# Two visits of scores ahead of the sums, in the first stage of an attention and FFN kernel

## What was changed

The order of TensorE's instructions in the loop of visits is changed; no other engine's program and no buffer is. Before, visit i's sums had the scores of visit i+1 ahead of them. Now this holds for visits 0 to 2; ahead of the sums of visit 3 stand the scores of visits 4 and 5, and from there on ahead of the sums of visit i stand the scores of visit i+2. The "scores" 24 and 25, behind the last visit, are the two S projections of the core's own tokens: the first moves from ahead of the sums of visit 23 to ahead of those of visit 22, the second from behind the last sums and Hadamard products to ahead of the sums of visit 23.

```diff
+TWO_AHEAD = 3
...
             warm_up()
             first_scores()
+            def scores(i):
+
+                if i < VISITS:
+                    pre_scores(i)
+                else:
+
+                    transposed("S", 0, i - VISITS)
+
             for i in range(VISITS):
-                if i + 1 < VISITS:
-                    pre_scores(i + 1)
-                else:
-
-                    transposed("S", 0, 0)
+                if i <= TWO_AHEAD:
+                    scores(i + 1)
+                if i >= TWO_AHEAD:
+                    scores(i + 2)
                 for sl in had_slice(i, LEVELS + 1):
                     hadamard(sl, 0)
                     hadamard(sl, 1)
...
                 for sl in had_slice(i, LEVELS + 1):
                     hadamard(sl, 2)
                     hadamard(sl, 3)
-            transposed("S", 0, 1)
             pe.wait_ge(pre_summed, VISITS)
```

## The computation

```python
s = clip(x @ Ws, -32, 32)                    # (T, 16*64)
z = cumlogsumexp(s, axis=time)
p = exp(s - z); g = exp(z_before - z)
hk = hk * g + k[:, None] * p[None, :]        # scanned over time
ok = q @ hk; pv = softmax(ok)
hv = hv * g + p[:, None] * v[None, :]        # scanned over time
o = pv @ hv
x = layernorm(x + (rmsnorm(o) * silu(x @ Wg)) @ Wo)
x = layernorm(x + fwht(silu(x @ W1.T) * (x @ W3.T)) @ W2.T)
```

## Where the time went without the edit

| what | value |
|---|---|
| time, median of 3 runs | 656.36 us (656.23 to 666.15) |
| the profiled execution, its own time | 661.84 us |
| span of its slowest core (core 3) | 660.0 us |
| TensorE busy in the span | 628.8 us (95%) |
| VectorE busy | 421.0 us (64%) |
| ScalarE busy | 257.9 us (39%) |
| GpSimd busy | 263.0 us (40%) |
| granted TensorE clock, by core | 0.960 to 0.988 of full speed |

### One profiled run, no edit

One profiled execution on the slowest core, in us unless ns is written; L12 is line 12 of the kernel. 1 busy time (PEld: TensorE's weight loads), 2 busy tenths in 40 slices (PEclk: granted clock), 3 DMA queues, 4 the chain that ended last, 5 costly groups with the idle time before them and its releaser, 6 DMA issues.

```text
span 660.0 us, 8354 instructions; the slowest of 8 cores (652.5 to 660.0 us)
## 1 busy us (share of the span) xinstructions
PE 628.8 (95%) x3236; PEld 519.8 (79%) x3236; DVE 421.0 (64%) x634; ACT 257.9 (39%) x428; POOL 263.0 (40%) x173
## 2 busy tenths in 40 slices
PE   7879999998999999999999999999989899999996
PEld 4658678786788877888788887888867888888885
DVE  4778989888864767367783677836689651232335
ACT  5344543343622542435424354243534241333211
POOL 2845644334500432354623546235442643444200
PEclk8888998999989999999999999999998889899999
DMA  8523433230250112102131021311112433330001
GB/s 232 194 102 122 120 134 96 96 95 33 64 192 1 64 65 65 37 29 63 35 96 34 31 60 37 96 32 33 58 41 65 129 95 97 95 96 32 1 1 64
DMA packets 22135, 50.02 MB, mean 76 GB/s; under 512 B 1744, under 2 KB 10064, under 8 KB 21456
## 3 DMA queue, kind: packets, MB, share of 16 engines
q1 hardware_dynamic: 13264, 41.10, 20.3%
q10 hardware_dynamic: 8832, 8.39, 4.0%
HBM read 44.24 MB, written 5.24 MB: 75 GB/s over the span
## 4 chain that ended last, share of the span: by engine, by line
PE 68%; DVE 19%; issue 5%; ACT 5%; DMA 3%; SPq 0%; DVEq 0%
PE bank L56 11%; PE bank L58 10%; PE bank L57 10%; DVE proj L748 6%; PE bank L1237 3%; PE bk_ov L1274 2%; PE bk_ok L1392 2%; PE bk_ab L56 2%; PE bank L1242 2%; PE bk_ab L57 2%; PE bk_ab L58 2%; DVE part_lo L781 2%; ACT part_hi L565 1%; DMA proj<-w2t 1%; PE bk_u L58 1%
## 5 line engine op out<-in xcount | busy, mean ns | idle before, releaser
L477 POOL TENSOR_TENSOR pack_lo<-stage,pack_hi 128x1024 fp32r<-128x1024 f32 (+1 forms) x67 | 163.2, 2452 | 207.5 <-ACT pack_hi L528 207.4
L528 ACT ACTIVATE pack_hi<-stage 128x1024 fp32r<-128x1024 f32 x68 | 68.7, 1044 | 11.0 <-PE bk_ov L58 8.3
L748 DVE TENSOR_TENSOR proj<-proj 128x1024 f32<-128x1024 f32 x32 | 63.2, 1977 | 3.7 <-DMA proj<-w2t 3.7
L56 PE MATMUL bank<-pack_hi,x_hi 128*128 128x512 f32 x124 | 52.5, 424 | 0.0
L58 PE MATMUL bank<-pack_hi,x_lo 128*128 128x512 f32 x124 | 48.9, 394 | 0.0
L56 PE MATMUL bank<-x_hi,pack_hi 128*128 128x512 f32 x120 | 48.8, 407 | 0.0
L57 PE MATMUL bank<-pack_lo,x_hi 128*128 128x512 f32 x124 | 48.6, 392 | 0.0
L57 PE MATMUL bank<-x_lo,pack_hi 128*128 128x512 f32 x120 | 48.4, 403 | 0.0
L58 PE MATMUL bank<-x_hi,pack_lo 128*128 128x512 f32 x120 | 48.3, 403 | 0.0
L56 PE MATMUL bank<-ws_hi,pack_hi 128*128 128x512 f32 x88 | 35.1, 399 | 0.5 <-POOL pack_lo L477 0.5
L58 PE MATMUL bank<-ws_hi,pack_lo 128*128 128x512 f32 x88 | 34.8, 396 | 0.0
(11 more groups left out here) (308 smaller groups left out, 1710.2 us busy)
## 6 DMA issues: line engine op xcount, KB each, us to landing
stage<-w SPq DMA_DIRECT2D x16, 512.0 KB, 4.2
stage<-wkv SPq DMA_DIRECT2D x12, 512.0 KB, 3.8
stage<-x_pre SPq DMA_DIRECT2D x11, 512.0 KB, 3.6
proj<-w2t ACTq DMA_DIRECT2D x4, 1024.0 KB, 6.0
w2f<-rows ACTq DMA_DIRECT2D x4, 1024.0 KB, 5.7
stage<-wg SPq DMA_DIRECT2D x8, 512.0 KB, 3.4
stage<-wo SPq DMA_DIRECT2D x8, 512.0 KB, 4.0
stage<-w2f SPq DMA_DIRECT2D x8, 512.0 KB, 4.1
```

What stands on the lines that cost most here:

```text
L56: pe.matmul(out, a_hi, b_hi, start=(start and n == 0), stop=False)
L477: pool.tensor_tensor(lo[:, at], stage_of(name)[0][:, at], hi[:, at], ALU.subtract).then_inc(pack_ready, 1)
L528: act.activation(parts(name)[0][:, span(name)], raw[:, span(name)], ACT.Copy).then_inc(pack_hi_ready, 1)
L748: dve.tensor_tensor(dst[:, :, e], src[:, :, 0], src[:, :, 1], ALU.subtract if e else ALU.add)\
```

## Forecast, written ahead of the run

VectorE was taken to set the first stage's pace. KV packs 1.5 us earlier plus 0.8 us that K had lagged them let K start 2.3 us earlier, carried to the end by a busy TensorE: 654.0 us, range 651.0 to 657.2.

## On the chip

About level: a run takes 0.43% less time than it did.

The changed kernel takes 653.15 us (median), the kernel before 656.23 us in the same comparison: 3.1 us less, a ratio of 0.9957 with a 95% interval of 0.9945 to 0.9969. The interval allows a gain of 2.0 to 3.6 us. On the chips of the later runs some cores were granted a mean clock of 0.89 to 0.95 and set the time, so from there only cores granted 0.97 or more from 100 to 170 us are compared ("cores with a full clock"), and spans only on a die whose four cores had a mean clock of 0.97 or more ("the undisturbed die").

What follows compares the result with a forecast made beforehand.

Steps and rivals of the forecast that it cites:

- the sum of 2.3 us: Start of the K projections: 1.5 us from earlier KV packs plus 0.8 us K had lagged them, carried to the end.
- VectorE sets the pace, TensorE merely fills its waits: First stage: VectorE, busy 34.86 of 39 us, is the limit; TensorE fills some waits with one more score product.
- The one wait of VectorE for a score goes, 1.5 us: First stage, before a clip: VectorE's only wait for TensorE vanishes, so the last sums start 1.5 us earlier.
- Making scores earlier shortens nothing on VectorE: First stage: earlier scores shorten no work on VectorE or ScalarE and leave their order untouched; 0 us.
- K can start 0.8 us earlier beyond VectorE's gain: End of stage: K began 0.8 us after the KV packs; the S projection made earlier lets TensorE recover that.
- The way to a slower kernel, that later sums hold up ScalarE's rounding: In 20 visits, sums behind one more score product free ScalarE's rounding buffer late, some 0.15 us each: 659 us.

## Afterwards

### Why the prediction held, and where its sum was wrong

The forecast was 654.0 us (651.0 to 657.2), and 653.15 us were measured. The main cause is that VectorE, which sets the pace of the 24 visits, gets through them earlier: 2.1 us on half of the cores and 3.9 us on the others, 3.0 us on the mean, of a measured gain of 3.1 us (2.0 to 3.6). The end of the stage adds nothing. Of the 3.0 us a wait for scores that the forecast named is worth 1.6 us; the rest comes from VectorE and GpSimd taking turns in another order, which it did not name. That the sum of 2.3 us came so near has luck in it. "Clip n" below is VectorE's clipping of the scores of visit n, from 0 to 23.

- **"VectorE sets the pace, TensorE merely fills its waits" was right.** TensorE still waits for VectorE some 8 us, only ahead of other products (score products in place of sums), and a VectorE that was held up less reached the last clip 1.6 us earlier with TensorE's order untouched.
- **"The one wait of VectorE for a score goes, 1.5 us" was right.** The step in which it lay, from clip 18 to 19, fell from 6.2 to 4.6 us on every core. It was seen with an early lead only: with the lead begun at visit 16, where TensorE has no idle time, the step rose to 6.8 us, because Hadamard products were put off instead and ScalarE waited for them.
- **"Making scores earlier shortens nothing on VectorE" failed.** VectorE's instructions and their order were the same, but not how long they took. A butterfly of the Hadamard transform takes 1.21 us when it begins ahead of GpSimd's split of an x block (its lower half) and 3.41 us when it begins behind it. The additional score product ends the sums later, these free the x buffer later, ScalarE and GpSimd come later, and VectorE goes first: this is worth 0.6 us from clip 13 to 15 on every core, and 1.7 us from clip 6 to 10 on half of them. With only ScalarE held back ahead of four x blocks in the kernel before, and TensorE's order untouched, VectorE reached the last clip 1.6 us earlier, and the spans of four cores granted 0.97 or more fell by 1.4 us.
- **"K can start 0.8 us earlier beyond VectorE's gain" failed.** The sum let GpSimd's KV packs, the split weights that the K projections wait for, come earlier by all of VectorE's gain. They came 0.8 us less early, 16.4 us behind the last clip in place of 15.6 us, since the last sums and Hadamard products now stand behind the moved projection; K starts 16.5 us behind the last clip before and after. With the two S projections moved alone K came 0.2 us later behind it, and with the second one put back the visits kept their whole gain.
- **The way to a slower kernel, that later sums hold up ScalarE's rounding, did not come in the changed kernel.** The later sums did hold up ScalarE, but on its x blocks, and there the delay helped. Begun at visit 16, the lead did make VectorE wait 2.7 us at once for ScalarE's upper half, but what held ScalarE up were late Hadamard products and not that buffer.

So the predicted 2.3 us were 1.5 us rightly and 0.8 us wrongly counted, and a gain of 0.6 us on every core and 1.7 us on half of them was not seen. How the measured time itself divides is settled less well than the traces: with the second S projection put back alone the spans of four cores at a full clock were too scattered (651.0 us, standard deviation 1.8) to be told from either the changed kernel (650.2 us) or the one before (652.6 us). No run takes the wait for scores away alone either.

### What to carry to other kernels

When a change delays one engine's release of a buffer, look at which transfer or split then starts later, and against whose instruction it will run; where VectorE and GpSimd both read two SBUF operands, a few tenths of a microsecond decided here which of them stood still, and one butterfly took 3.41 or 1.21 us by it. Work taken ahead on an engine is worth most where it fills idle time: the same lead, begun where TensorE was busy, cost 0.6 us in the visits. And at the end of a stage, follow every operand of the next one, since a move that brings one forward may put another back by as much.

### What the runs showed of the hardware

A wait of some 2.8 us of TensorE was followed by the lower clock (1.2 GHz) on some cores and by the full clock (2.4 GHz) on others, in one execution of the same program, and two rhythms of the other engines went with it. Where the sums of visit 5 ended so late that ScalarE waited 0.19 us or more for them, clip 6 to 10 took 25.2 to 25.4 us on cores with a full clock from 100 to 170 us; where ScalarE waited 0.18 us, on two cores, it took 27.1 us, as where it did not wait at all. A slower TensorE made the stage shorter by 1.8 us there.

The time for which one of the two engines stands still is inside its recorded duration and shows as no wait: one and the same butterfly of VectorE is recorded with 1.21 or 3.41 us, and one and the same split of GpSimd with 2.63 or 3.31 us.
